# Attention scores against block-placed keys over all 128 rows, in place of 32-row strips

## The chip, the core and the metric

One core of a Trainium2 chip runs the whole program. TensorE multiplies, VectorE (DVE), ScalarE (ACT) and GpSimd (POOL) do the elementwise work, SyncE (SP) issues most transfers. The metric is the device time of one execution in microseconds (us), the median of several runs.

## What is computed

Two layers on 2048 tokens (8 batches of 256) of width 128. Each layer is an attention with 16 heads of 8 columns, a layer norm, a routed feed-forward of experts, and a layer norm. The change lies in the attention alone:

```python
scores = jnp.einsum('bqhd,bkhd->bhqk', q, k) / np.sqrt(hd)     # hd = 8, 16 heads
attn = jax.nn.softmax(scores, axis=-1)
out = jnp.einsum('bhqk,bkhd->bqhd', attn, v).reshape(B, L, D)
return out @ Wo.T + bo
```

The first layer rotates q and k by position (rope); the second has q from x and k, v from a latent of 32 columns.

## The kernel before

**Layout.** A head's query and key are each written as 32 numbers (`aug`: the float16 value and what rounding left over, plus two columns that carry the row's maximum, and zeros). Four heads, numbered q = 0 to 3, stand one above the other on the 128 partitions, 32 rows each; four such groups (j = 0 to 3) make the 16 heads. `QT` holds the transposed queries and `keyT` (a view of the tile `keys`) the transposed keys, both 128 x 4 x 256 float16, two buffers each by the batch's parity.

**Two passes over the scores.** `s1` (line 814) computes scores with queries on the partitions, 128 queries x 2 heads x 256 keys into one PSUM bank per unit u = 0 to 15; VectorE takes the row maxima from it (line 1560). `max_transposes` (line 874) then transposes the queries again with the maximum in their extra columns, ScalarE copies them to `QT2`, and `st` (line 832) computes the transposed scores less the maximum, one head per unit v = 0 to 15. ScalarE's exp (line 1314) writes them to `prob`, and `av` (line 849) multiplies them with the values, four heads into four strips of 32 output partitions; one call is four matmuls (eight records). Both `s1` and `st` use one head's 32 rows per matmul, so a unit is two matmuls of 256 columns, on the row strip q of TensorE's array.

**Order.** Each engine has its order written by hand. `pe_iteration(i)` runs, for u = 0 to 15, `s1` of batch i, and between these `st` and the first `av` of batch i-1, the last `av`, `bt` (line 866), `out_transposes` (883) and `out_product` (890) of batch i-2, `query_transposes` (1054) and `key_transposes` (1065) of batch i+1, and the two halves of the projection `front_proj` (1032, 1033; in the second layer 1039 to 1044 and `front_latent`, 1012) of batch i+2. `soft_units(u)` is the table that says after which u which `st` stands. `s1` writes banks 0 and 1 by turns and waits until VectorE has read the bank two units ago; `st` writes banks 2 and 3 and waits for the exp two units ago. In the order before, the four units that stand together nearly always have four different q. Iterations i = 2 to 5 of each layer hold all of these; 6 lacks the projection, 7 the projection and the transposes, 0 and 1 the later stages.

**Keys.** ScalarE's `keys_evac` (line 1408) copies the transposed keys from bank 6 to `keyT`, two copies of 512 columns a batch. POOL builds `aug` and the rope of the coming batches, and once in the first layer adds the output bias to X (`XB`, line 671). The tile `keys` also serves, at the end of the second layer, as a buffer for two slices of the experts' results.

Of the kernel before, what the change touches and what calls it, by code (L numbers as in the profile page):

```python
# [7 lines left out]
F32 = mybir.dt.float32  # L8
# [55 lines left out]
def program(nc, d):  # L64
    ctx = ExitStack()
    with ctx:
# [3 lines left out]
        def sem(name):  # L70
# [54 lines left out]
        keys = sb("keys", [P, 2 * TOK])  # L125
        keyT = [keys[:, 512 * i:512 * i + 512].bitcast(F16).rearrange("p (j l) -> p j l", j=NJ) for i in range(2)]
# [55 lines left out]
        slice_of = [Y[:, :, :], XB[:, :, :]] + [keys[:, TOK * i:TOK * i + TOK].rearrange("p (t c) -> p t c", c=P)  # L182
                                                for i in range(2)]
# [63 lines left out]
        kt_ready = sem("kt_ready")  # L247
# [396 lines left out]
        def _(pool):  # L644
# [156 lines left out]
        def _(pe):  # L801
            def s1(lay, i, par, u):

                g = i + NB * lay
                qt, jp, q = u // 8, (u % 8) // 4, u % 4
                rows = slice(HP * q, HP * q + HP)
                if u == 0:
                    pe.wait_ge(tq_ready, g + 1)
                if u in (0, 4):
                    pe.wait_ge(kt_ready, 2 * g + u // 4 + 1)  # L810
                if not (isinstance(i, int) and g == 0 and u < 2):
                    pe.wait_ge(s1_used, 16 * g + u - 1)
                for j in range(2):
                    last = nc.tensor.matmul(bank[S1B[u % 2]][:, L * j:L * j + L], QT[par][rows, 2 * jp + j, P * qt:P * qt + P],  # L814
                                            keyT[par][rows, 2 * jp + j, :], start=True, stop=True)
                last.then_inc(s1_done, 1)

            def st(lay, b, par, v):
# [3 lines left out]
                rows = slice(HP * q, HP * q + HP)  # L822
# [71 lines left out]
            def pe_iteration(lay, i, par, soft_on, front_on, tail_on):  # L894
# [5 lines left out]
                if tail_on:  # L900
                    st(lay, i - 2, par, 14)
                    st(lay, i - 2, par, 15)
                for u in range(16):
                    s1(lay, i, par, u)
                    if u == 1 and tail_on:
                        bt(lay, i - 2, 0)
# [5 lines left out]
                    if u == 3 and soft_on:  # L912
                        st(lay, i - 1, nxt, 1)
# [6 lines left out]
                    if u == 3 and tail_on:  # L920
                        av(lay, i - 2, par, 3, 1)
# [6 lines left out]
                    if u == 7 + late and proj_on:  # L928
                        front_proj(lay, i + 2, par, 1)
                    if u in (10, 12) and soft_on:  # L930
                        av(lay, i - 1, nxt, 1, u // 12)
                    if u == 13 and tail_on:
                        out_transposes(lay, i - 2)
                    if u == 13 and front_on:
# [123 lines left out]
            def key_transposes(lay, b, par):  # L1058
                g = b + NB * lay
                pe.wait_ge(aug_ready, g + 1)  # L1060
                if not (isinstance(b, int) and b == 0):
                    pe.wait_ge(kt_ready, 2 * g)
# [243 lines left out]
        def _(act):  # L1306
# [26 lines left out]
            def act_iteration(lay, i, par, soft_on, front_on, tail_on):  # L1333
# [14 lines left out]
                if soft_on:  # L1348
                    max_queries(lay, i)
                    exps(lay, i - 1, (0, 1))  # L1350
                if proj_on and lay == 1:
                    lat_evac(i + 2)
                if tail_on:
                    ot_evac(lay, i - 2, 1)
                if soft_on:
                    exps(lay, i - 1, (2, 3))
                if proj_on:
                    front_evac(lay, i + 2, par, 0)
                if soft_on:
                    exps(lay, i - 1, range(4, 9))  # L1360
                if proj_on:
# [768 lines left out]
```

## Time and profile before

| | us |
|---|---|
| median of 3 runs | 696.43 (696.2 to 698.92) |
| the profiled execution, its own time | 696.43 |
| its span in the trace | 694.3 |
| attention of the first layer, up to its last unit of maxima | about 17 to 140 |
| attention of the second layer, likewise | about 290 to 407 |

The rest is routing and experts, which the change leaves alone. A busy time counts an engine as busy from an instruction's start to its modelled end, so overlapping matmuls can make TensorE look full when its array isn't. In the chain of waits an entry lasts until the next one takes over, so there the length is that of a step, not of an instruction.

### The profile page before, as it was taken

The numbers are of one execution on the slowest core, as the hardware profiler recorded it, in microseconds if no ns is written. First come the engines' busy times: TensorE is split into PE (matmuls) and PEld (weight loads), VectorE is DVE, ScalarE is ACT, GpSimd is POOL, SyncE is SP. The second block draws the span as 40 slices with busy tenths as digits, with TensorE's granted clock in tenths as the row PEclk, the third lists the DMA queues.
The fourth block names the chain that finished last, engine by engine and source line by source line (L and its number), as shares of the span: only waits on it lengthen the run. The fifth ranks groups of instructions, "written<-read, shape, count | busy, mean of one in ns | idle before, by whom it ended". The sixth has DMA issues, their size and how long they took to land.

```text
span 694.3 us, 16586 instructions
## 1 busy us (share of the span) xinstructions
PE 535.6 (77%) x4855; PEld 369.8 (53%) x4856; DVE 449.2 (65%) x1654; ACT 389.6 (56%) x1071; POOL 355.2 (51%) x461
## 2 busy tenths in 40 slices
PE   5679999989114981799999989248988988888980
PEld 2224544445103980444455446137877877888870
DVE  5578998943674424767999964866555555555447
ACT  2048888862101761638999863116666666666663
POOL 3657667150003684652333342335777777777750
PEclk9999999975555996759999995559999999999995
DMA  6602350020100136084130001034454445444563
GB/s 184 168 24 56 101 170 3 1 42 6 19 0 21 49 40 200 17 250 131 34 107 1 2 1 46 16 101 152 163 166 162 151 161 166 162 153 159 168 236 121
DMA packets 66446, 67.94 MB, mean 98 GB/s; under 512 B 17235, under 2 KB 47331, under 8 KB 65862
## 3 DMA queue, kind: packets, MB, share of 16 engines
q1 hardware_dynamic: 57846, 53.25, 23.8%
q0 software_dynamic: 8544, 13.98, 8.3%
q8 instruction: 31, 0.51, 0.3%
q14 instruction: 25, 0.20, 0.1%
HBM read 31.57 MB, written 13.25 MB: 65 GB/s over the span
## 4 chain that ended last, share of the span: by engine, by line
PE 41%; DVE 16%; issue 15%; DMA 10%; POOL 8%; ACT 4%; SPq 3%; DVEq 2%; POOLq 0%; ACTq 0%
PE bank L849 9%; PE bank L832 6%; PE bank L814 5%; DMA prob<-xs,idx_g 4%; POOL prob L720 3%; DMA parts<-rt,idx_s 3%; PE bank L1204 3%; POOL parts L739 2%; PE bank L866 2%; DVE passed L1742 2%; PE bank L1032 2%; ACT prob L1314 2%; PE bank L890 2%; PE bank L1093 1%; PE bank L1044 1%
## 5 line engine op out<-in xcount | busy, mean ns | idle before, releaser
L1560 DVE TENSOR_REDUCE mx<-bank 128x2 f32<-128x512 f32 x256 | 163.4, 686 | 37.8 <-PE bank L814 36.1
L1314 ACT ACTIVATE prob<-bank 128x512 f32<-128x512 f32 x256 | 141.1, 603 | 44.1 <-PE bank L832 20.3
L720 POOL DMA_INDIRECT prob<-xs,idx_g x96 | 93.2, 971 | 86.7 <-DVE idx_g L1960 44.9
L1465 ACT ACTIVATE XT<-bank,prob 128x128 f32<-128x128 f32 x320 | 91.3, 368 | 49.4 <-PE bank L1204 49.4
L1226 PE MATMUL bank<-W,XT 128*128 (+1 forms) x768 | 106.3, 281 | 14.1 <-issue 12.3
L1226 PEld LDWEIGHTS bank<-W,XT 128*128 128x128 f32 x768 | 93.3, 192 | 17.4 <-issue 17.2
L739 POOL DMA_INDIRECT parts<-rt,idx_s x80 | 79.6, 995 | 27.7 <-issue 21.2
L1204 PE MATMUL bank<-rt,prob 128*128 128x128 f32 x640 | 87.4, 280 | 0.0
L849 PE MATMUL bank<-prob,vaug 128*32 128x256 f32 x1024 | 83.8, 418 | 0.0
L814 PE MATMUL bank<-keys,QT 32*128 32x256 f16 x512 | 78.0, 293 | 4.2 <-DVE mx L1560 2.0
L1204 PEld LDWEIGHTS bank<-rt,prob 128*128 128x128 f32 x640 | 79.1, 194 | 1.1
L1458 ACT COPY rt<-bank 128x128 f32<-128x128 f32 x96 | 26.2, 273 | 84.3 <-PE bank L1196 84.1
L832 PE MATMUL bank<-QT,keys 32*128 32x256 f16 x512 | 69.0, 286 | 4.0 <-ACT prob L1314 2.6
L1956 DVE TENSOR_SCALAR_CACHE_REDUCE hit<-bank,slot_at 128x128 f32<-128x128 f32 x96 | 39.9, 415 | 39.7 <-PE bank L1212 34.3
L1985 DVE CAST idx_s<-prob 128x1 int32 (+1 forms) x96 | 14.9, 155 | 70.7 <-DMA parts<-rt,idx_s 40.4
L667 POOL TENSOR_TENSOR vaug<-vraw,ones 128x256 f32<-128x256 f32 x16 | 11.6, 725 | 81.0 <-PE bank L849 81.0
L1196 PE MATMUL bank<-ident,prob 128*128 128x128 f32 x96 | 30.1, 314 | 25.6 <-DMA prob<-xs,idx_g 25.5
L832 PEld LDWEIGHTS bank<-QT,keys 32*128 32x128 f16 x512 | 20.4, 93 | 54.6 <-ACT prob L1314 32.1
L1473 ACT ACTIVATE rt<-bank,gcol 128x128 f32<-128x128 f32 x96 | 36.7, 384 | 6.1 <-DMA parts<-rt,idx_s 3.3
L1975 DVE TENSOR_SCALAR ind<-slot_in,lom 128x128 f16<-128x128 f16 x176 | 39.9, 271 | 0.1
L678 POOL TENSOR_SCALAR mv<-mv 128x2 f32<-128x2 f32 (+2 forms) x10 | 3.5, 350 | 71.1 <-DVE mv L1624 62.1
L814 PEld LDWEIGHTS bank<-keys,QT 32*128 32x128 f16 x512 | 23.1, 94 | 29.6 <-DVE mx L1560 17.0
(270 smaller groups left out, 945.6 us busy)
## 6 DMA issues: line engine op xcount, KB each, us to landing
prob<-W SPq DMA_DIRECT2D x80, 258.0 KB
W<-in_w SPq DMA_DIRECT2D x48, 256.0 KB, 3.5
sum<-zero SPq DMA_DIRECT2D x3, 1024.0 KB, 9.8
xr<-XT SPq DMA_DIRECT2D x12, 128.0 KB, 2.0
xs<-X SPq DMA_DIRECT2D x2, 768.0 KB, 5.7
prob<-xs,idx_g POOLq DMA_INDIRECT x96
parts<-rt,idx_s POOLq DMA_INDIRECT x80, 2.3
XB<-sum SPq DMA_DIRECT2D x1, 1024.0 KB, 5.3
```

The costliest lines, as they stand in the source:

```text
L720: nc.gpsimd.indirect_dma_start(xg[:, q, 0:XW[lay]], None, xs[lay], bass.IndirectOffsetOnAxis(idx_g[:, q:q + 1], 0)).then_inc(gathered[q], 16)
L739: nc.gpsimd.indirect_dma_start(d["parts"], to, slot, None).then_inc(here, 16)
L814: last = nc.tensor.matmul(bank[S1B[u % 2]][:, L * j:L * j + L], QT[par][rows, 2 * jp + j, P * qt:P * qt + P], keyT[par][rows, 2 * jp + j, ...
L832: last = nc.tensor.matmul(st_bank(b, v)[:, L * kt:L * kt + L], keyT[par][rows, j, P * kt:P * kt + P], QT2[rows, j, :], start=True, stop=True)
L849: last = nc.tensor.matmul(bank[OTB][HP * q:HP * q + HP, L * (j % 2):L * (j % 2) + L], vaug[par][:, kt, 4 * j + q, :], prob[:, (4 * j + q) ...
L1204: last = nc.tensor.matmul(bank[2 + s % 2][:, P * f:P * f + P], w1, xsT[:, s % 4, :], start=True, stop=True)
L1226: last = nc.tensor.matmul(slot_bank(6, q), hid[:, q, f, :], w2, start=(lay == 1 and f == 0), stop=(f == NF - 1))
L1314: nc.scalar.activation(prob[:, v % 8, :, :], st_bank(b, v)[:, :], ACT.Exp, scale=SCALE).then_inc(exp_done, 1)
L1465: last = nc.scalar.activation(hid[:, q, f, :], bank[2 + q % 2][:, P * f:P * f + P], (ACT.Gelu_apprx_tanh, ACT.Gelu)[lay], bias=b1)
L1560: nc.vector.tensor_reduce(m_at, bank[S1B[u % 2]][:, :].rearrange("p (j k) -> p j k", j=2), AX.X, ALU.max).then_inc(s1_used, 1)
L1956: nc.vector.tensor_scalar(hit[:, q, :], bank[4 + q][:, 0:P], slot_at[:, at], bank[4 + q][:, P:P + 1], ALU.is_le, ALU.add, accum_out=tok[:, ...
L1975: last = nc.vector.tensor_scalar(ind[:, q, c, :], slot_in[:, :], lom[:, c, bass.ds(j + 6, 1)], None, ALU.is_ge)
```

## The change

**Keys in blocks.** `KB`, 128 x 4 x 4 x 256 float16 and two buffers, takes the place of `keyT`. In block q of group j only the 32 rows of head q are filled; the other 96 rows are zero, written once at the start by POOL. A matmul can then run over all 128 rows with the queries of four heads as they stand: a block picks out its head. `s1` becomes one matmul of 512 columns (two blocks, the same stationary queries); `st` stays two of 256, but over 128 rows.

**Copies.** The keys of heads q = 0, 1 are copied by ScalarE, those of q = 2, 3 by VectorE, each copy 32 partitions x 512: ScalarE has four a batch where it had two, VectorE four where it had none. The semaphore `kt_ready` is split into `kb_act` and `kb_dve`, and TensorE waits for both.

**Order.** The table of `st` units, the places of `av`, of the transposes and of the projection's second half (from u = 7 to u = 12), and the orders of ScalarE and VectorE are written anew.

```diff
 def soft_units(u):
-    return {2: [0], 3: [2], 4: [3], 6: [4, 5], 7: [6], 8: [7], 9: [8], 10: [9], 11: [10], 12: [11],
-            14: [12, 13]}.get(u, [])
+    return {2: [0, 1], 3: [2], 4: [3], 5: [4], 6: [5], 7: [6], 8: [7], 9: [8], 10: [9], 12: [10, 11],
+            14: [12], 15: [13]}.get(u, [])
...
+                nc.gpsimd.memset(KB[i][:, :, :, :].bitcast(I32), 0)
...
-                for j in range(2):
-                    last = nc.tensor.matmul(bank[S1B[u % 2]][:, L * j:L * j + L], QT[par][rows, 2 * jp + j, P * qt:P * qt + P],
-                                            keyT[par][rows, 2 * jp + j, :], start=True, stop=True)
-                last.then_inc(s1_done, 1)
+                nc.tensor.matmul(bank[S1B[u % 2]][:, :], QT[par][:, j, P * qt:P * qt + P],
+                                 KB[par][:, j, 2 * qp:2 * qp + 2, :], start=True, stop=True).then_inc(s1_done, 1)
...
-                                            keyT[par][rows, j, P * kt:P * kt + P], QT2[rows, j, :],
+                                            KB[par][:, j, q, P * kt:P * kt + P], QT2[:, j, :],
...
-                    if u == 7 + late and proj_on:
-                        front_proj(lay, i + 2, par, 1)
...
                     if u == 13 and front_on:
-                        query_transposes(lay, i + 1, nxt)
+                        key_transposes(lay, i + 1, nxt)
...
                     if u == 15 and front_on:
-                        key_transposes(lay, i + 1, nxt)
+                        query_transposes(lay, i + 1, nxt)
...
+                    if u == 12 and proj_on:
+                        front_proj(lay, i + 2, par, 1)
...
+            def keys_evac(lay, b, par, pair):
...
+                for q in range(2, 4):
+                    rows, js = slice(HP * q, HP * q + HP), slice(2 * pair, 2 * pair + 2)
+                    last = nc.vector.tensor_copy(KB[par][rows, js, q, :],
+                                                 half[M6][rows, 2 * L * pair:2 * L * pair + 2 * L].rearrange(
+                                                     "p (j k) -> p j k", j=2))
+                last.then_inc(kb_dve, 1)
```

TensorE, in an iteration with all stages, from the transposes of the maxima to the first half of the projection. Before:

```order
L874 MATMUL bank<-ident_h,aug 128x128 x8
L849 MATMUL bank<-prob,vaug 32x256 x8
L814 MATMUL bank<-keys,QT 128x256 x2
L832 MATMUL bank<-QT,keys 128x256 x2
L814 MATMUL bank<-keys,QT 128x256 x2
L832 MATMUL bank<-QT,keys 128x256 x2
L849 MATMUL bank<-prob,vaug 32x256 x4
L832 MATMUL bank<-QT,keys 128x256 x2
L814 MATMUL bank<-keys,QT 128x256 x2
L832 MATMUL bank<-QT,keys 128x256 x2
L814 MATMUL bank<-keys,QT 128x256 x2
L1032 MATMUL bank<-wqkv,xr 128x384
```

The same place now (872 is `max_transposes`, 847 `av`, 830 `st`, 1029 the projection):

```order
L872 MATMUL bank<-ident_h,aug 128x128 x8
L847 MATMUL bank<-prob,vaug 32x256 x8
L814 MATMUL bank<-KB,QT 128x512
L830 MATMUL bank<-QT,KB 128x256 x4
L814 MATMUL bank<-KB,QT 128x512
L847 MATMUL bank<-prob,vaug 32x256 x4
L830 MATMUL bank<-QT,KB 128x256 x2
L814 MATMUL bank<-KB,QT 128x512
L830 MATMUL bank<-QT,KB 128x256 x2
L814 MATMUL bank<-KB,QT 128x512
L1029 MATMUL bank<-wqkv,xr 128x384
```

The groups between the other stages stay nearly the same; the number of columns per unit does too, but each unit now takes the whole array.

VectorE at the end of such an iteration and the start of the next. Before:

```order
L1602 COPY QT<-bank 128x1024
L1560 TENSOR_REDUCE mx<-bank 128x2 x2
L1542 TENSOR_TENSOR Y<-bank,XB 128x256
L1572 TENSOR_SCALAR mneg<-mx 128x32
L1574 CAST aug<-mneg 128x2x16
L1576 TENSOR_TENSOR aug<-mneg,aug 128x2x16
L1549 BN_STATS stats<-Y 128x6 x2
L1560 TENSOR_REDUCE mx<-bank 128x2 x2
```

Now (1562 the maxima, 1612 the new copies, 1622 the queries, 1544 the output, 1578 to 1582 the maxima's columns):

```order
L1562 TENSOR_REDUCE mx<-bank 128x2 x2
L1612 COPY KB<-bank 32x2x256 x2
L1562 TENSOR_REDUCE mx<-bank 128x2 x2
L1622 COPY QT<-bank 128x1024
L1544 TENSOR_TENSOR Y<-bank,XB 128x256
L1578 TENSOR_SCALAR mneg<-mx 128x32
L1580 CAST aug<-mneg 128x2x16
L1582 TENSOR_TENSOR aug<-mneg,aug 128x2x16
L1612 COPY KB<-bank 32x2x256 x2
L1562 TENSOR_REDUCE mx<-bank 128x2 x2
```

The queries' copy moved behind the last maxima, the statistics to the middle of the next iteration, and two pairs of key copies came in.

## Rows read from the trace of the kernel before

**Rows 1.** The page: busy time of each engine, and the chain's shares by engine.

```profile
PE 535.6 (77%) x4855; PEld 369.8 (53%) x4856; DVE 449.2 (65%) x1654; ACT 389.6 (56%) x1071; POOL 355.2 (51%) x461
...
PE 41%; DVE 16%; issue 15%; DMA 10%; POOL 8%; ACT 4%; SPq 3%; DVEq 2%; POOLq 0%; ACTq 0%
```

**Rows 2.** Busy time by stretch: PE, PEld, DVE, ACT, POOL, granted clock, DMA.

```profile
80.00:100.00 20.00, 19.67 (x248) 10.30 (x242) 18.00 (x41) 17.81 (x39) 13.78 (x24) 1.00 0.80 228
```

**Rows 3.** Chain of waits, one full iteration: start, length, step.

```profile
85.75 0.49 PE bank L874 x8
86.25 1.00 PE bank L849 x16
...
87.65 0.61 ACT prob L1314
...
89.34 0.84 PE bank L1032 x2
90.18 0.16 PE bank L1033
90.34 0.44 PE bank L866 x4
...
96.36 0.37 PE bank L883 x2
96.73 0.45 PE bank L1054 x8
...
97.56 0.64 PE bank L890 x4
...
98.65 0.57 PE bank L849 x8
...
99.76 0.59 PE bank L866 x4
100.35 0.48 PE bank L874 x8
```

**Rows 4.** TensorE's instructions in order of time, one group of four score units.

```profile
87.18 0.28 PE L814 MATMUL bank<-keys,QT 32*128 32x256 f16 x1
87.19 0.28 PE L832 MATMUL bank<-QT,keys 32*128 32x256 f16 x1
87.19 0.28 PE L814 MATMUL bank<-keys,QT 32*128 32x256 f16 x1
87.20 0.28 PE L832 MATMUL bank<-QT,keys 32*128 32x256 f16 x1
...
87.52 0.64 PE L849 MATMUL bank<-prob,vaug 128*32 128x256 f32 x8
```

**Rows 5.** Groups by line and form, 60 to 140 us: busy, mean ns.

```profile
L1408 ACT COPY keys<-bank 128x512 f16<-128x512 f16 x10 | 5.9, 589 | 0.0
...
L1602 DVE COPY QT<-bank 128x1024 f16<-128x1024 f16 x5 | 3.5, 691 | 0.5
```

**Rows 6.** Chain of waits, last iterations of the first layer's attention.

```profile
114.94 0.48 PE bank L874 x8
...
128.43 0.45 PE bank L874 x8
...
140.38 0.25 DVE aug L1574
```

**Rows 7.** Chain of waits, a full iteration of the second layer.

```profile
322.47 0.45 PE bank L874 x8
...
336.94 0.47 PE bank L874 x8
```

**Rows 8.** POOL's instructions in order of time, first layer, iteration 0.

```profile
34.33 4.50 POOL L671 TENSOR_TENSOR XB<-X,bo 128x2048 f32<-128x2048 f32 x1
```

**Rows 9.** Chain of waits at the same place.

```profile
36.39 2.49 DVE mneg L1572
```

**Rows 10.** Busy time by stretch, second layer's iteration 1 (columns as in rows 2).

```profile
309.00:312.00 3.00, 3.00 (x15) 1.50 (x14) 1.83 (x3) 2.44 (x5) 3.00 (x8) 0.50 0.76 215
```

More of the change, by code:

```diff
@@ L123, in program @@
         QT = [sb(f"QT{i}", [P, NJ, L], F16) for i in range(2)]
-        keys = sb("keys", [P, 2 * TOK])
-        keyT = [keys[:, 512 * i:512 * i + 512].bitcast(F16).rearrange("p (j l) -> p j l", j=NJ) for i in range(2)]
+        KB = [sb(f"KB{i}", [P, NJ, 4, L], F16) for i in range(2)]
         QT2 = sb("QT2", [P, NJ, L], F16)
@@ L181, in program @@
         sum_of = [Y[:, :, :], XB[:, :, :], own_sum]
-        slice_of = [Y[:, :, :], XB[:, :, :]] + [keys[:, TOK * i:TOK * i + TOK].rearrange("p (t c) -> p t c", c=P)
-                                                for i in range(2)]
+        slice_of = [Y[:, :, :], XB[:, :, :]] + [KB[i][:, :, :, :].rearrange("p a b c -> p (a b c)").bitcast(F32)
+                                                .rearrange("p (t c) -> p t c", c=P) for i in range(2)]
         n_slice = sb("n_slice", [P, 4], I32)
@@ L1350, in act_iteration @@
                     exps(lay, i - 1, (0, 1))
+                if tail_on:
+                    ot_evac(lay, i - 2, 1)
                 if proj_on and lay == 1:
                     lat_evac(i + 2)
-                if tail_on:
-                    ot_evac(lay, i - 2, 1)
                 if soft_on:
-                    exps(lay, i - 1, (2, 3))
+                    exps(lay, i - 1, range(2, 8))
                 if proj_on:
@@ L1359, in act_iteration @@
                 if soft_on:
-                    exps(lay, i - 1, range(4, 9))
-                if proj_on:
-                    front_evac(lay, i + 2, par, 1)
-                if soft_on:
-                    exps(lay, i - 1, (9, 10, 11))
+                    exps(lay, i - 1, (8, 9))
                 if tail_on:
@@ L1407, in keys_evac @@
                     act.wait_ge(st_done, 16 * (g - 2) + 8 * pair + 8)
-                nc.scalar.copy(keyT[par][:, 2 * pair:2 * pair + 2, :],
-                               half[M6][:, 2 * L * pair:2 * L * pair + 2 * L]).then_inc(kt_ready, 1)
+                for q in range(2):
+                    rows, js = slice(HP * q, HP * q + HP), slice(2 * pair, 2 * pair + 2)
+                    last = nc.scalar.copy(KB[par][rows, js, q, :],
+                                          half[M6][rows, 2 * L * pair:2 * L * pair + 2 * L].rearrange(
+                                              "p (j k) -> p j k", j=2))
+                last.then_inc(kb_act, 1)
             def front_evac(lay, b, par, t):
@@ L1565, in dve_iteration @@
                         norm(lay, i - 2, 1)
+                    if u == 11 and i > 2:
+                        output_statistics(lay, i - 3)
                     if u == 13 and front_on:
+                        keys_evac(lay, i + 1, nxt, 0)
+                    if u == 15 and front_on:
                         q_evac(lay, i + 1, nxt)
@@ L1595, in dve_last @@
                         norm(lay, i - 1, 0)
+            def keys_evac(lay, b, par, pair):
+                g = b + NB * lay
+                dve.wait_ge(tk_done, g + 1)
+                if not (isinstance(b, int) and g < 2):
+                    dve.wait_ge(st_done, 16 * (g - 2) + 8 * pair + 8)
+                for q in range(2, 4):
+                    rows, js = slice(HP * q, HP * q + HP), slice(2 * pair, 2 * pair + 2)
+                    last = nc.vector.tensor_copy(KB[par][rows, js, q, :],
+                                                 half[M6][rows, 2 * L * pair:2 * L * pair + 2 * L].rearrange(
+                                                     "p (j k) -> p j k", j=2))
+                last.then_inc(kb_dve, 1)
             def q_evac(lay, b, par):
```

49 lines of the change are left out of this document (28 added, 21 removed).

## The prediction, made before the changed kernel ran

> **What bounds the kernel now.** I read the page first for the balance of the engines, then the busy times of one stretch in the middle of an attention, then the chain of waits through one full iteration, then TensorE's instructions in order of time. The page says that TensorE is the busiest engine and carries the largest part of the chain [rows 1]. In the stretch from 80 to 100 us it is busy 19.67 of 20 us, VectorE 18.00, ScalarE 17.81, POOL 13.78, at a granted clock of 1.00, the 2.4 GHz level [rows 2]. So the attention is close to balanced, with TensorE ahead. A busy TensorE proves little, though, so the chain has to be read: from one step of the maxima's transposes to the next it takes 100.35 - 85.75 = 14.6 us, and nearly all steps on it are TensorE's; the exp of 0.61 us at 87.65 is one of the few of another engine [rows 3]. A full iteration of the second layer takes the same, 336.94 - 322.47 = 14.5 us [rows 7].
>
> What each step costs on TensorE, from that chain: maxima's transposes 0.48; a lone `av` call 0.57, two in a row 1.00, so 0.50 each; the projection 0.84 + 0.16 per half; `bt` 0.59 behind scores and 0.44 behind the projection; `out_transposes` 0.37; the query's transposes 0.45 (the key's are the same eight instructions); `out_product` 0.64 [rows 3]. All steps but the scores: 0.48 + 1.00 + 6 x 0.57 + 2 x 1.00 + 0.59 + 0.44 + 0.37 + 2 x 0.45 + 0.64 = 9.84 us. The scores and the waits around them therefore have 14.6 - 9.84 = 4.8 us for 32 units, 0.15 us a unit.
>
> How can that be? A column of two-byte numbers costs 0.16 us / 384 by the bias matmul at 90.18 [rows 3], so a unit of 512 columns should take 0.213 us. The instructions in order of time answer: four matmuls of four different row strips start at 87.18, 87.19, 87.19 and 87.20, and the next stage starts at 87.52 [rows 4]. Eight matmuls, 2048 columns, went through in 0.34 us; one behind the other they need 0.85. The strips work side by side, two matmuls deep (0.213 us), plus 0.13 us around the group.
>
> **What the change does, part by part.**
>
> *The scores in full rows (removes the concurrency).* Every unit now holds the whole array, so 32 units cost 32 x 0.213 = 6.83 us in series. With the other steps unchanged an iteration takes TensorE 9.84 + 6.83 = 16.7 us. Between units and `av` calls the layout still changes, from full rows to four column strips. The trace shows what a step costs on entry to an `av`: 0.57 - 0.50 = 0.07 us, already in the sum; on leaving one it shows 0.13 around a strip group. There are 7 places where scores or another stage follow an `av`; I take 0.07 for each, the nearer kind of change, 0.5 us together, so 17.2 us: **+2.6 us an iteration**. Lower bound: nothing on leaving, `av` at 0.50 throughout and `bt` at 0.44, since no row strips stand ahead of them: 16.7 - 0.4 - 0.15 = 16.1, +1.5. Upper bound: 0.13 seven times and half a microsecond of waits for VectorE or ScalarE that no row shows: 18.1, +3.5.
>
> *Fewer instructions.* `s1` has half the matmuls and weight loads. The loads run ahead beside other matmuls; I cost it at nothing, since columns and not instructions set the length.
>
> *VectorE's four key copies.* The trace has no 32 x 512 copy of this kind. Nearest above is the queries' copy, 1024 columns at 691 ns [rows 5]; half of it is 346 ns. So four cost 1.4 to 2.8 us an iteration. I take 1.6, as fixed parts don't halve. VectorE's load now is 18.00 / 20 x 14.6 = 13.1 us [rows 2]; it becomes 14.7 (14.5 to 15.9), under 17.2. TensorE's new length covers it. Without that cover it would be a bound of its own at about 14.7, so even free matmuls could not win. Behind the second pair of copies waits the first maximum of the next iteration, and behind that TensorE's third `s1`; meanwhile TensorE has `st` units, `bt`, the transposes and two `av` calls, 0.43 + 0.44 + 0.48 + 1.00 us and more, to do. I see the wait as covered.
>
> *ScalarE's two extra copies.* 2 x 0.589 = 1.2 us [rows 5], on a load of 17.81 / 20 x 14.6 = 13.0 [rows 2]: 14.2 at most, covered too. The waits for exps that the chain now shows become rarer, because units come further apart; that gain is in the sum, since I took no wait into the 17.2.
>
> *Iterations 6 and 7.* Iteration 6 takes 128.43 - 114.94 = 13.5 us [rows 6] without a projection. After: TensorE 17.2 - 2.0 = 15.2, VectorE 14.7; I take 15.3, +1.8. In iteration 7 it is 140.38 - 128.43 = 12.0 us from the transposes to the second of the maxima's three closing steps [rows 6]. After, TensorE's own list from the transposes to the last `s1` is 17.2 - 2.0 - 0.9 (no transposes of keys and queries) less what stands outside that stretch (`out_product`, three `st`, one `av`, `bt`, two `s1`: 0.64 + 0.64 + 0.57 + 0.44 + 0.43) = 11.6 us; a last maximum, the output and two small steps add 1.4: 13.0, +1.0.
>
> *Iterations 0 and 1.* They run largely at half clock: in the second layer's iteration 1 the grant is 0.50, the 1.2 GHz level, with TensorE busy 3.00 of 3.00 us [rows 10]. There serial units cost double, but only 16 or 30 of them stand there and VectorE's maxima or loads pace much of it. I take +0.9 for each iteration 1 and +1.5 for the second layer's iteration 0 (bounds 0 and +3 each). In the first layer's iteration 0 something is gained: the step `mneg` on VectorE takes 2.49 us [rows 9] while POOL runs the 4.50 us bias sum from 34.33 [rows 8]. The projection's second half now comes five units later, so the rope and the bias sum behind it start some 3 us later, and `mneg` gets done ahead of it: I take -1.5 (0 to -2.3).
>
> *The start.* POOL's two zero fills come before anyone computes, and TensorE's first products wait for their inputs and the bias anyway. A few tenths of extra key copies before the first `s1` vanish in the wait for the first load. Nothing.
>
> *Sum.* Eight full iterations 8 x 2.6 = 20.8; iterations 6: 3.6; iterations 7: 2.0; iterations 1: 1.8; iterations 0: 0.0. Together +28.2 us on the span of 694.3, so 722.5; with the 2.1 us that the profiled execution has beyond its span, **724.6 us**. That execution equals the median of 696.43, so it is the forecast for the median.
>
> **The rivals.**
>
> *Layout changes are what costs (faster than before).* If a change between row strips, full rows and column strips stalls TensorE by much more than I read, the new order gains: before there are 21 changes in an iteration by TensorE's order, now 14, as scores next to transposes or projections no longer change anything. At 0.13 us [rows 4] seven fewer give 0.9 us against the 2.1 of columns that are added. To break even the 9.84 us of other steps would have to fall to 14.6 - 6.83 = 7.8; it decides when a lone `av` falls from 0.57 to about 0.35 and the others in proportion. At 7.4 the time is 696.4 - 8 x 0.4 = 693. Against it: two `av` in a row, with no change between them, still take 0.50 each [rows 3]. Chance 0.04. The Trainium skill, page "TensorEngine Tiling (Array Packing)", section Key Properties, says that changing the tiling mode drains TensorE, and that is the rule that speaks for this change; the 0.07 and 0.13 us here agree with a drain, though with a short one.
>
> *The clock rises sooner.* Full rows might count for more than strips, so that iterations 0 and 1, at half clock now [rows 10], run at full. VectorE's 14.7 us stay as a floor, so at most some 2.5 us come back in each: -7, 717.6 us. Nothing in the profile shows what the grant answers to. Chance 0.10.
>
> *VectorE becomes the bound.* If its copies cost as much as the 691 ns row each, it has 15.9 us, and with maxima that come in bursts the waits no longer hide: some 18.2 us an iteration, +1.0 on eight and as much again in iterations 6 and 7: 735 us. For it: at the seam of two iterations VectorE has queries, output, maxima's steps and copies in a row. Chance 0.13.
>
> *The change does nothing measurable,* because waits that I counted as part of the scores' 4.8 us vanish and overlap returns elsewhere: 697 us. The lower bound of 16.1 us speaks against it. Chance 0.03.
>
> **How the numbers follow.** The forecast as worked out has 0.70. Its own bounds, +1.5 and +3.5 an iteration with the small terms along, reach from about 711 to 735. The clock's case lies inside; VectorE's case at the upper end. I set the range at 709 to 737. A measurement of this kernel can tell 0.5% from no change, 3.5 us. Faster by more than that 0.04, within it 0.03, slower 0.93.
>
> **What would show it.** In the trace after, matmuls of `s1` start at least 0.21 us apart at full clock and never four within 0.02 us; a full iteration, by the starts of the maxima's transposes, takes 16.1 to 18.1 us; VectorE and ScalarE are less busy in share although they do more; the chain in the attention is nearly all TensorE. Lone `av` calls at 0.35 us would show the first rival, a grant of 1.00 in the second layer's iterations 0 and 1 the second, long entries of the maxima (1562) in the chain the third. I am wrong if an iteration stays under 15.5 us.

## The result, and the profile after

| | before | after |
|---|---|---|
| median, us | 696.32 (694.80 to 698.92, 4 runs) | 715.73 (714.72 to 717.56, 4 runs) |
| ratio to before | | 1.030, interval 1.026 to 1.034 |
| profiled execution: its time, span | 696.43, 694.3 | 721.07, 719.2 |
| full iteration, first layer | 14.6 | 17.46 |
| full iteration, second layer | 14.5 | 17.25 |

Slower, by 19.4 us; 724.6 was forecast. The profiled execution of after lies 5.3 us above its median, so what follows compares stretches of the two traces and not their ends. A length "from transposes to transposes" is the distance between the starts of two steps `max_transposes` in the chain.

The page of after, the lines that answer to [rows 1]:

```profile
PE 555.2 (77%) x4599; PEld 401.1 (56%) x4600; DVE 486.6 (68%) x1718; ACT 413.2 (57%) x1103; POOL 358.7 (50%) x463
...
PE 41%; DVE 19%; issue 16%; DMA 9%; POOL 8%; SPq 3%; ACT 2%; DVEq 1%; POOLq 0%; ACTq 0%
```

TensorE has 256 instructions fewer and is busy 20 us longer; VectorE is busy 37 us longer, and its share of the chain rose from 16 to 19%.

TensorE's instructions of after in order of time, scores between `bt` and an `av` (line 814 is `s1`, 830 `st`, 847 `av`; columns: start, duration, engine, line, operation, operands):

```profile
100.49 0.38 PE L830 MATMUL bank<-QT,KB 128*128 128x256 f16 x2
100.70 0.38 PE L814 MATMUL bank<-KB,QT 128*128 128x512 f16 x1
100.92 0.38 PE L830 MATMUL bank<-QT,KB 128*128 128x256 f16 x2
101.14 0.38 PE L814 MATMUL bank<-KB,QT 128*128 128x512 f16 x1
```

One unit of 512 columns starts every 0.21 to 0.22 us. Before, four units stood side by side in 0.34 us [rows 4]; now they take 0.86.

The chain of waits of after through one full iteration (start, length, step), which answers to [rows 3]:

```profile
95.05 0.62 PE bank L872 x8
95.67 1.00 PE bank L847 x16
96.67 0.39 PE bank L814
...
99.41 0.65 PE bank L1029 x2
...
100.21 0.44 PE bank L864 x4
...
104.17 0.22 PE bank L881 x2
...
107.94 0.42 DVE KB L1612
...
108.37 0.43 DVE KB L1612
...
109.44 0.68 DVE mx L1562
110.12 0.60 DVE QT L1622
110.72 0.33 DVE Y L1544
111.05 0.80 DVE mneg L1578
...
112.51 0.62 PE bank L872 x8
```

From 95.05 to 107.19 every step is TensorE's. Then the chain goes over VectorE for 5.3 us: two key copies, the last maxima, the queries' copy, the output, `mneg`. I call this stretch the seam. Before, nearly all steps there were TensorE's too [rows 3]. Is TensorE idle in the seam? Busy time of after by stretch (columns as in [rows 2]), the seam and then the whole iteration:

```profile
107.19:112.51 5.32, 5.04 (x53) 2.90 (x50) 5.12 (x11) 4.70 (x10) 4.11 (x7) 1.00 0.11 29
95.05:112.51 17.46, 17.18 (x157) 9.30 (x157) 15.53 (x34) 14.26 (x30) 9.64 (x17) 1.00 0.77 216
```

By the busy time it is not: 17.18 of 17.46 us. Both engines are close to the bound at once, TensorE with its serial columns and VectorE by the order of its work in the seam. The same stretch of before, in the same view:

```profile
85.75:100.35 14.60, 14.27 (x176) 7.13 (x174) 13.01 (x30) 12.80 (x28) 9.65 (x17) 1.00 0.75 217
```

VectorE grew by 2.5 us an iteration. Of this 1.7 are the four key copies; the groups by line and form of after (60 to 140 us; busy, mean ns of one) give those, and a surprise, `mneg`, which took 189 ns on average before:

```profile
L1612 DVE COPY KB<-bank 32x512 f16<-32x512 f16 x18 | 7.7, 426 | 0.4
...
L1578 DVE TENSOR_SCALAR mneg<-mx 128x32 f32<-128x32 f32 x4 | 3.5, 876 | 0.0
```

All of this is the first layer. In a full iteration of the second the chain of after is TensorE's alone, in the seam too, and `mneg`, with no POOL work beside it, takes 0.17 us. The iteration by stretch, then `mneg` in it:

```profile
351.84:369.10 17.26, 17.23 (x164) 10.30 (x162) 14.88 (x34) 14.65 (x31) 5.53 (x10) 1.00 0.17 51
```

```profile
367.97 0.17 DVE L1578 TENSOR_SCALAR mneg<-mx 128x32 f32<-128x32 f32 x1
```

So there VectorE's copies are covered, as the prediction had it. Stretch by stretch, from the steps' starts in the two traces:

| stretch | before | after | measured | forecast |
|---|---|---|---|---|
| start to the second batch's transposes, layer 1 | 56.45 | 60.13 | +3.7 | -0.6 |
| four full iterations, layer 1 | 58.5 | 69.8 | +11.3 | +10.4 |
| iteration 6, layer 1 | 13.5 | 15.6 | +2.1 | +1.8 |
| iteration 7, layer 1, to its closing step | 12.0 | 12.8 | +0.9 | +1.0 |
| from there to the first routing step (`passed`) | 40.2 | 31.0 | -9.3 | 0 |
| from there to the second layer's first transposes | 125.8 | 126.9 | +1.1 | +1.5 |
| iteration 1, layer 2 | 15.9 | 18.3 | +2.4 | +0.9 |
| its second to its eighth transposes, layer 2 | 84.3 | 98.0 | +13.7 | +13.2 |
| tail of layer 2, to the routing | 27.7 | 21.9 | -5.8 | 0 |
| routing and experts of layer 2 | 260.0 | 264.8 | +4.7 | 0 |

The sum is the 24.9 us between the spans. The last row had no term, and no run took it apart. From the second layer's first routing step to the end the four other kernels with `KB` take 261.3 to 264.8 us and the six others with `keyT` 259.0 to 262.8 (after 264.4, before 259.3, by the start of `top`), so it can be scatter, a cost of `KB` there, or both. The iterations came out as worked out, a little above. Two things were not in the sum: the start lost time instead of gaining some, and the tails (what runs once the last maxima are taken) gave 15 us back.

The tails, busy time by stretch, first after and then before:

```profile
165.00:168.00 3.00, 2.62 (x28) 1.39 (x29) 1.01 (x3) 1.12 (x3) 3.00 (x5) 1.00 0.00 0
174.00:177.00 3.00, 3.00 (x42) 1.75 (x41) 1.21 (x4) 1.35 (x4) 0.00 (x0) 1.00 0.17 27
```

```profile
150.00:153.00 3.00, 2.72 (x22) 0.46 (x14) 0.35 (x1) 0.69 (x2) 2.05 (x3) 0.50 0.00 0
159.00:162.00 3.00, 3.00 (x20) 1.58 (x19) 0.60 (x2) 1.59 (x4) 0.73 (x1) 0.50 0.00 0
```

In both, TensorE is busy 2.6 to 3.0 of 3 us. Before, it does so at a granted clock of 0.50, 20 matmuls in the second stretch; after, at 1.00, 42. Here, while the last batch's `st` units run, which stand apart by the exps, the grant falls with strips and stays with full rows.

The start, chain of waits of after, then POOL's row beside it:

```profile
36.52 0.78 DVE mneg L1578
37.31 4.48 DVE aug L1580
```

```profile
37.20 4.49 POOL L672 TENSOR_TENSOR XB<-X,bo 128x2048 f32<-128x2048 f32 x1
```

The bias sum did move 2.9 us later [rows 8], and `mneg` did get through ahead of it. But the next instruction, the cast to `aug` that takes 0.25 us elsewhere, then took 4.48: the whole of the sum. It begins 0.11 us after POOL's. Before, `mneg` had met the sum's last 2.4 us only [rows 8, 9]. The Trainium skill, page "SBUF — State Buffer", section "SBUF: two separate sides", describes an exclusive lock on a port pair shared by VectorE and GpSimd, held for a whole instruction. The two rows agree with it: they end within 0.1 us of each other, at 41.8 and 41.7.

### The profile page after: what moved, and what is told of

Same layout as the page of the kernel before. It is cut to its first block, busy times and chain, and to the rows that moved or that the text cites. A ratio compares the mean times of both kernels' runs of the same rounds, so it can differ in the third digit from the quotient of the medians.

```text
span 719.2 us, 16215 instructions
## 1 busy us (share of the span) xinstructions
PE 555.2 (77%) x4599; PEld 401.1 (56%) x4600; DVE 486.6 (68%) x1718; ACT 413.2 (57%) x1103; POOL 358.7 (50%) x463
## 4 chain that ended last, share of the span: by engine, by line
PE 41%; DVE 19%; issue 16%; DMA 9%; POOL 8%; SPq 3%; ACT 2%; DVEq 1%; POOLq 0%; ACTq 0%
PE bank L847 8%; PE bank L814 8%; PE bank L830 7%; DMA prob<-xs,idx_g 4%; POOL prob L721 4%; PE bank L1202 4%; DMA parts<-rt,idx_s 2%; DVE mx L1562 2%; DVE passed L1762 2%; POOL parts L740 2%; PE bank L1224 2%; PE bank L864 1%; DMA KB<-parts 1%; PE bank L1029 1%; PE bank L1041 1%
## 5 line engine op out<-in xcount | busy, mean ns | idle before, releaser
L1562 DVE TENSOR_REDUCE mx<-bank 128x2 f32<-128x512 f32 x256 | 166.5, 686 | 34.7 <-PE bank L814 31.7
L1224 PE MATMUL bank<-W,XT 128*128 (+1 forms) x768 | 107.7, 284 | 13.2 <-issue 11.7
L814 PE MATMUL bank<-KB,QT 128*128 128x512 f16 x256 | 100.6, 408 | 9.4 <-DVE QT L1622 3.9
L1224 PEld LDWEIGHTS bank<-W,XT 128*128 128x128 f32 x768 | 94.6, 194 | 16.8 <-issue 16.4
L830 PE MATMUL bank<-QT,KB 128*128 128x256 f16 x512 | 91.3, 279 | 0.0
L1202 PE MATMUL bank<-rt,prob 128*128 128x128 f32 x640 | 89.7, 285 | 0.0
L1202 PEld LDWEIGHTS bank<-rt,prob 128*128 128x128 f32 x640 | 81.5, 199 | 1.1
L847 PE MATMUL bank<-prob,vaug 128*32 128x256 f32 x1024 | 77.2, 389 | 0.0
L830 PEld LDWEIGHTS bank<-QT,KB 128*128 128x128 f16 x512 | 44.0, 99 | 40.7 <-issue 15.9
L814 PEld LDWEIGHTS bank<-KB,QT 128*128 128x128 f16 x256 | 25.5, 101 | 42.5 <-DVE mx L1562 30.2
L1408 ACT COPY KB<-bank 32x512 f16<-32x512 f16 x64 | 36.7, 573 | 5.9 <-PE bank L1063 4.1
```

Source lines behind the costliest of these rows:

```text
L814: nc.tensor.matmul(bank[S1B[u % 2]][:, :], QT[par][:, j, P * qt:P * qt + P], KB[par][:, j, 2 * qp:2 * qp + 2, :], start=True, stop=True).t ...
L847: last = nc.tensor.matmul(bank[OTB][HP * q:HP * q + HP, L * (j % 2):L * (j % 2) + L], vaug[par][:, kt, 4 * j + q, :], prob[:, (4 * j + q) ...
L1202: last = nc.tensor.matmul(bank[2 + s % 2][:, P * f:P * f + P], w1, xsT[:, s % 4, :], start=True, stop=True)
L1224: last = nc.tensor.matmul(slot_bank(6, q), hid[:, q, f, :], w2, start=(lay == 1 and f == 0), stop=(f == NF - 1))
L1562: nc.vector.tensor_reduce(m_at, bank[S1B[u % 2]][:, :].rearrange("p (j k) -> p j k", j=2), AX.X, ALU.max).then_inc(s1_used, 1)
```

## The experiments

My theory was the prediction's: the serial columns lengthen the iteration, and the order and the copies are covered. Its rival: the order and the copies at the seam do it. For the tails: full rows keep the granted clock up, against no such effect. Intervals are those of the ratio to the kernel before, run on the same chip.

**e1: the new order and the split copies, scores in strips again.**

```diff
-                nc.tensor.matmul(bank[S1B[u % 2]][:, :], QT[par][:, j, P * qt:P * qt + P],
-                                 KB[par][:, j, 2 * qp:2 * qp + 2, :], start=True, stop=True).then_inc(s1_done, 1)
+                for j in range(2):
+                    last = nc.tensor.matmul(bank[S1B[u % 2]][:, L * j:L * j + L],
+                                            QT[par][rows, 2 * jp + j, P * qt:P * qt + P],
+                                            KB[par][rows, 2 * jp + j, q, :], start=True, stop=True)
+                last.then_inc(s1_done, 1)
...
-                                            KB[par][:, j, q, P * kt:P * kt + P], QT2[:, j, :],
+                                            KB[par][rows, j, q, P * kt:P * kt + P], QT2[rows, j, :],
```

> The changed kernel with the scores' matmuls put back to 32-row strips (two matmuls of 256 columns per unit, reading the filled rows of the key blocks); the new order, the new blocks and all key copies stay. Theory (the loss is the strips' concurrency, order and copies are covered or nearly so): groups of four units go through in about 0.35 us again, a full iteration falls from 17.4 to what VectorE needs with its four copies, 14.9 to 15.3 us, and the tails of both attentions fall back to half clock; about 704 us (700 to 708). Rival (the new order and the copies are what costs, through waits at the seam of two iterations): a full iteration stays above 16.5 us, 712 us or more.

Measured: 734.48 us (728.32 to 739.12), 1.054 of before (1.048 to 1.060); a full iteration 17.40 us, 16.8 in the second layer. The rival was right, and more than right: without a single full-row score the kernel is slower than after. Its chain shows who waits:

```profile
93.26 0.42 DVE KB L1617
...
94.16 1.29 DVE mx L1567 x2
95.45 0.60 DVE QT L1627
...
96.38 0.70 DVE mneg L1583
```

What follows: an iteration near 17.4 us doesn't by itself prove the serial columns. In the first layer order and copies reach it alone.

**e6: the new order alone** (strips, `keyT` and ScalarE's two copies as before). Part of the edit, against after:

```diff
-                for q in range(2):
-                    rows, js = slice(HP * q, HP * q + HP), slice(2 * pair, 2 * pair + 2)
-                    last = nc.scalar.copy(KB[par][rows, js, q, :],
...
-                last.then_inc(kb_act, 1)
+                nc.scalar.copy(keyT[par][:, 2 * pair:2 * pair + 2, :],
+                               half[M6][:, 2 * L * pair:2 * L * pair + 2 * L]).then_inc(kb_act, 1)
...
-                    if u == 13 and front_on:
-                        keys_evac(lay, i + 1, nxt, 0)
```

> The kernel before with the new order alone: strips, the old key tile, one ScalarE copy of 128 partitions per pair, no key copies on VectorE. Theory A (VectorE's four key copies, most of them at the seam of two iterations, made the 17.4 us of the run with strips and new order): a full iteration falls to 15.0 to 15.7 us; about 712 us with the tails at half clock. Theory B (the new order itself costs, as it holds VectorE's maxima back in places): a full iteration stays at 16.5 us or more; about 728 us.

Measured: 724.21 us (719.62 to 726.95), 1.038 (1.032 to 1.043), a full iteration 16.76 us. The iteration is the one of B, the time lies between A's and B's, nearer B's. The order alone costs 2.2 us an iteration, and the start is later too: the second batch's transposes stand at 62.8 us, not 56.5. Its chain at the seam:

```profile
93.14 0.68 DVE mx L1561
93.82 0.60 DVE QT L1604
94.42 0.33 DVE Y L1543
94.75 0.88 DVE mneg L1575
```

The queries' copy now stands between the last maxima and `mneg`, and `mneg` itself takes 0.88. From the start of the last maxima to the transposes at 96.28 it is 3.1 us in which TensorE can only work off what it has. That need not be the whole of the 2.2: with the same matmuls TensorE's busy time rose from 14.27 to 16.14 us an iteration, so strips may also stand side by side less often in this order. And in the second layer, where nothing holds `mneg`, e6 takes 16.55. No run parts the two.

**e7: the split copies alone** (strips, the old order, ScalarE two and VectorE two copies per pair of groups, into `keyT`). VectorE's part of the edit:

```diff
+                for q in range(2, 4):
+                    rows = slice(HP * q, HP * q + HP)
+                    last = nc.vector.tensor_copy(keyT[par][rows, 2 * pair:2 * pair + 2, :],
+                                                 half[M6][rows, 2 * L * pair:2 * L * pair + 2 * L])
+                last.then_inc(kb_dve, 1)
```

> The kernel before, strips and old order, with each pair's keys copied by four copies of 32 partitions as in the change, two by ScalarE and two by VectorE (the first two behind the last maxima, the others behind the closing steps). Theory A: VectorE's 1.7 us more and the later seam bring a full iteration to 16.3 us or more, about 718 us. Theory B (copies covered, the order costs): 14.9 to 15.3 us, 700 to 704 us.

Measured: 723.17 us (721.65 to 724.74), 1.039 (1.034 to 1.044); iterations of 16.0 and then 16.74 us, 15.9 and 16.65 in the second layer: the iteration of A, the time 5 us above it. In the chain one pair of copies stands between the maxima and the output, another ahead of the next maxima; the first of each pair:

```profile
88.19 0.42 DVE keys L1615
...
90.24 0.42 DVE keys L1615
```

All four, 1.70 us, are on the chain. VectorE was busy only 14.96 of 16.74 us there, TensorE 15.08: no engine is full, and still the copies cost what they last.

**e8: full rows, the old order, ScalarE makes all eight key copies.**

```diff
+                for q in range(4):
+                    rows, js = slice(HP * q, HP * q + HP), slice(2 * pair, 2 * pair + 2)
+                    last = nc.scalar.copy(KB[par][rows, js, q, :],
```

> The kernel before with full rows for all scores and key blocks, but the old order and all eight key copies a batch on ScalarE (2.9 us more a batch there, about 16 of 17 us), none on VectorE. Theory (units in series take TensorE 16.7 us an iteration whatever the order): a full iteration of 16.7 to 17.8 us, tails at full clock: 708 to 720 us. Rival (columns in series are hidden behind other waits, and only order and copies cost): an iteration under 15.7 us, 690 us or less.

Measured: 745.93 us (742.34 to 747.80), 1.069 (1.064 to 1.075), a full iteration 19.5 us. This was none of the cases expected. Meant to take VectorE out of the question, it made a new wait: the copies stand ahead of the exps and of `QT2` on ScalarE. Its chain:

```profile
75.59 0.58 ACT KB L1407
...
77.27 0.59 ACT prob L1311
77.87 0.45 ACT KB L1407
...
80.10 0.59 ACT QT L1322
...
80.74 0.39 PE bank L829 x2
```

It says nothing on the floor, but shows that a copy of a quarter of the partitions lasts as long (0.58) as one of all of them (0.59, [rows 5]).

**e9 and e10: full rows alone, and with the new order.** The matmuls run over all 128 rows of `keyT`, unblocked, so the scores of four heads are summed; the exp has scale 0, so that every probability is one. Neither kernel computes the attention. ScalarE makes its two old copies. The edit of e9:

```diff
-                for j in range(2):
-                    last = nc.tensor.matmul(bank[S1B[u % 2]][:, L * j:L * j + L], QT[par][rows, 2 * jp + j, P * qt:P * qt + P],
-                                            keyT[par][rows, 2 * jp + j, :], start=True, stop=True)
-                last.then_inc(s1_done, 1)
+                nc.tensor.matmul(bank[S1B[u % 2]][:, :], QT[par][:, 2 * jp, P * qt:P * qt + P],
+                                 keyT[par][:, 2 * jp:2 * jp + 2, :], start=True, stop=True).then_inc(s1_done, 1)
...
-                                            keyT[par][rows, j, P * kt:P * kt + P], QT2[rows, j, :],
+                                            keyT[par][:, j, P * kt:P * kt + P], QT2[:, j, :],
...
-                                         scale=SCALE).then_inc(exp_done, 1)
+                                         scale=0.0).then_inc(exp_done, 1)
```

> Full rows alone: the kernel before, old order and old key copies, with s1 as one matmul of 128 rows x 512 columns and st over 128 rows, read from the old key tile, so that four heads' scores are summed in each; the exp has scale 0, so every probability is one and nothing else depends on the scores. No instruction's shape or place differs otherwise. Theory (columns in series set a floor of 16.7 us an iteration on TensorE): a full iteration of 16.7 to 17.5 us with tails at full clock; 702 to 712 us. Rival (order and copies alone make the change slow; serial columns fit into TensorE's waits): under 15.5 us, 690 us or less.

> As the run before (summed scores, exp with scale 0), but in the new order: the change without its key copies. With strips this order took 16.76 us an iteration, and with VectorE's and ScalarE's extra copies 17.40. Theory (TensorE's series is a floor of 16.7, the seam adds what VectorE does alone): 16.8 to 17.3 us, tails at full clock, 705 to 712 us. Rival (full rows cost nothing in this order, the copies all): 16.76 us or less. A full iteration above 17.4 us would say that copies cost nothing beside full rows.

Measured: e9 701.03 us (699.26 to 703.02), 1.009 (1.006 to 1.012), a full iteration 16.69 us; e10 700.45 us (698.08 to 706.86), 1.011 (1.006 to 1.015), a full iteration 17.24 us. The iterations came as expected, and the tails ran at full clock, as expected too; the times are lower than expected, by 1.0 and 4.6 us. e10 reaches its first transposes at 35.4 us where before needs 40.0, which the expectations had not. And these kernels have other data behind the attention: from the last `passed` to the second layer's first transposes e9 takes 96.8 us where before takes 100.5. So their times are not used here, only their stretches inside an attention. e9 by stretch, a full iteration of the first layer and one of the second:

```profile
89.65:106.34 16.69, 16.69 (x159) 9.66 (x157) 13.25 (x30) 13.03 (x29) 9.65 (x17) 1.00 0.60 165
...
335.94:352.98 17.04, 17.04 (x165) 10.41 (x163) 13.25 (x30) 13.42 (x29) 5.54 (x10) 1.00 0.39 115
```

TensorE is busy all of both, and its chain has no other engine. In the first layer that is 9.84 + 6.83 = 16.67, the prediction's sum before its 0.5 for leaving an `av`, but by two errors that cancel. Some steps of e9's chain:

```profile
91.10 0.32 PE bank L813
91.42 0.22 PE bank L830 x2
...
93.62 0.65 PE bank L1030 x2
...
101.94 0.22 PE bank L881 x2
...
103.47 0.45 PE bank L888 x4
```

Behind full rows the projection takes 0.65 where it took 0.84 behind strips, `out_transposes` 0.22 where 0.37, `out_product` 0.45 where 0.64 [rows 3]. With all of these the steps other than scores are 9.13 us, not 9.84. A unit that follows an `av` takes 0.32 or 0.33, not 0.22: 0.11 more in six places, 0.66 together. (The seventh `av` has a projection behind it, which takes 0.84 there too and is in the 9.13.) That makes 6.83 + 0.66 = 7.49 of the 7.56 that are left of 16.69.

**e2 and e3: the tails.** e2 is after, with strips in the last batch's `st` alone:

```diff
+                rows = slice(HP * q, HP * q + HP) if last_batch(b) else slice(0, P)
...
-                                            KB[par][:, j, q, P * kt:P * kt + P], QT2[:, j, :],
+                                            KB[par][rows, j, q, P * kt:P * kt + P], QT2[rows, j, :],
```

e3 is before, with full rows there alone: POOL, which is free by then, copies the last batch's keys into zeroed blocks in the unused half of `keys`.

```diff
-                    last = nc.tensor.matmul(st_bank(b, v)[:, L * kt:L * kt + L],
-                                            keyT[par][rows, j, P * kt:P * kt + P], QT2[rows, j, :],
+                    at = slice(P * kt, P * kt + P)
+                    k_in = KL[:, j, q, at] if last_batch(b) else keyT[par][rows, j, at]
+                    q_in = QT2[:, j, :] if last_batch(b) else QT2[rows, j, :]
+                    last = nc.tensor.matmul(st_bank(b, v)[:, L * kt:L * kt + L], k_in, q_in,
...
+                for q in range(4):
+                    rows = slice(HP * q, HP * q + HP)
+                    nc.gpsimd.tensor_copy(KL[rows, :, q, :], keyT[1][rows, :, :]).then_inc(kl_ready, 1)
```

> The changed kernel with strips only in the last batch's st units of each layer, which run in the attention's tail; all else full rows. Theory (full rows hold the granted clock in the tail): the grant falls to 0.50 there as it did before, the first layer's tail (last closing step of the maxima to the first count of the selection) goes from 31 back to about 40 us, the second layer's by some 6: about 730 us (724 to 732). Rival (the tails kept the clock for another reason, such as where the stage fell in time): no change, 716 us.

> The kernel before with full rows for the last batch's st units alone: idle GpSimd copies that batch's keys into zeroed blocks during iteration 7 (four copies per layer). Theory (full rows hold the clock in the tail): grant 1.00 through most of both tails, first tail 40 to about 31 us, second 6 less: about 682 us (679 to 687). Rival (the clock depends on what ran before the tail, full rows in all iterations): 696 us or a little more for GpSimd's copies.

Measured: e2 728.27 us (726.19 to 730.47), 1.049 (1.044 to 1.054), that is 12.5 above after. e3 681.00 us (679.77 to 682.33), 0.980 (0.976 to 0.985), that is 14 below before, with the iteration unchanged at 14.6. Both tails of e3 by stretch, then the second tail of e2:

```profile
153.00:156.00 3.00, 3.00 (x34) 1.93 (x32) 1.45 (x5) 1.45 (x4) 0.96 (x2) 1.00 1.15 226
406.00:409.00 3.00, 3.00 (x32) 2.19 (x33) 1.73 (x6) 1.36 (x3) 0.96 (x2) 1.00 0.39 101
```

```profile
445.00:448.00 3.00, 3.00 (x18) 1.71 (x18) 0.85 (x3) 0.00 (x0) 0.24 (x1) 0.50 0.02 5
```

From the last batch's maxima transposes to the first `passed` the first tail takes 30.0 to 30.3 us in every trace with full rows there (after, e3, e4, e5, e8, e9, e10), and 37.0 to 39.5 with strips (before 39.5, e1 37.0, e6 37.6, e7 38.6). There is one exception: in e2's own trace the first tail took 30.6 at a grant of 1.00, and only the second fell. In the second tail the grant stayed at 1.00 while scores ran in all seven with full rows and fell in all five with strips. So with strips the fall is likely, not certain, and the 30.6 says that what costs the time is the clock, not the strips as such.

**e4 and e5: the bias sum later.** POOL's sum goes behind its work for the second batch, in e4 on after, in e5 on e3.

```diff
-                stream_and_bias(lay)
+                if lay == 1:
+                    stream_and_bias(lay)
                 pool_iteration(lay, 1, 1)
...
+                if lay == 0 and isinstance(i, int) and i == 1:
+                    stream_and_bias(lay)
```

> The changed kernel with GpSimd's 4.5 us bias sum of the first layer moved behind the building of batch 2's queries and keys, away from the closing steps of iteration 0's maxima. Theory (the bias sum holds up VectorE's small copy, 4.47 us where it takes 0.24): those steps end at about 38 instead of 42.5 us, the second iteration starts 4.5 us earlier: about 711.5 us, ratio to the changed kernel 0.994. Rival (the second iteration then waits for something else, or meets a lower clock for longer): 714 to 716 us.

> The kernel before with full rows for the last batch's st units, as in the third run, and the first layer's bias sum moved behind the building of batch 2's queries and keys. Theory: the closing step of 2.49 us in iteration 0 falls to some 0.2 us and the next iteration starts 2 us earlier: about 679 us. Rival (that time is lost again in iteration 1, which waits for loads or GpSimd): 681 us.

Measured: e4 712.47 us (710.97 to 717.16, 6 runs), 1.027 (1.023 to 1.031); the first maxima's transposes start at 38.74 instead of 42.58, and the cast takes 0.70. By the trace 3.5 us are still there at the second batch; the medians differ by 3.3, though the two intervals overlap. e5 678.69 us (677.12 to 681.17, 6 runs), 0.975 (0.971 to 0.979): **the fastest version, 18.2 us below the runs of before beside it (696.87) and 37.0 below after.** VectorE's row and POOL's in its start, in order of time:

```profile
35.95 0.18 DVE L1588 TENSOR_SCALAR mneg<-mx 128x32 f32<-128x32 f32 x1
```

```profile
42.77 4.52 POOL L674 TENSOR_TENSOR XB<-X,bo 128x2048 f32<-128x2048 f32 x1
```

`mneg` has its 0.18 us back, and the sum, of the same length, meets nothing that TensorE waits for. In the trace the second batch's transposes stand at 53.53 us, in e3's at 56.14; the intervals of e3's and e5's ratios overlap, so the times alone don't show this gain.

## Why the prediction came out as it did

The three parts of the change, put in one after another by either path, from 14.60 us an iteration in the first layer, and below it from 14.49 in the second:

| full rows first | | order first | |
|---|---|---|---|
| + full rows (e9) | 16.69, +2.09 | + new order (e6) | 16.76, +2.16 |
| + new order (e10) | 17.24, +0.55 | + split copies (e1) | 17.40, +0.64 |
| + split copies (after) | 17.46, +0.22 | + full rows (after) | 17.46, +0.06 |
| *second layer:* + full rows (e9) | 17.04, +2.55 | + new order (e6) | 16.55, +2.06 |
| + new order (e10) | 17.10, +0.06 | + split copies (e1) | 16.79, +0.24 |
| + split copies (after) | 17.26, +0.16 | + full rows (after) | 17.26, +0.47 |

In the first layer each part alone costs about 2 us; together they cost 2.9. They don't add: TensorE's serial columns and VectorE's seam fill the same time.

- **Sign and size of a full iteration.** Forecast +2.6 (17.2), measured +2.86 (17.46) and +2.77 (17.26), inside the bounds. In the second layer it came by the way forecast. In the first it was partly luck: the forecast gives all of 17.2 to TensorE's columns, where e9 measures 16.69, and nothing to order and copies, which add 0.77 there. Units start 0.21 us apart and never four at once, as it said.
- **The columns as the cause.** Right for the larger part, shown by e9: 16.69 and 17.04, with TensorE busy throughout. In the first layer the term was 0.5 too large: the steps beside the scores fell by 0.7, held at 9.84 in the sum, and leaving an `av` costs 0.11, not 0.07, for a unit.
- **"TensorE's new length covers it" for VectorE's copies, and the new order costed at nothing: this step failed in the first layer.** The copies' size was right (1.70 us for four, 1.6 taken), the cover was not. I set VectorE's busy sum, 14.7, beside TensorE's 17.2. e6 and e7 show that with strips order and copies each cost 2.1 us an iteration while VectorE is busy 13.76 and 14.96. Under full rows 0.55 and 0.22 of this stay visible. What I left out was the path between the last maxima and their transposes: the first pair of copies and the queries' copy moved into or ahead of it, and POOL's rope fell beside `mneg`. The wait that I did look at, behind the second pair, was covered: after 95.05 the chain is TensorE's. In the second layer, with the same copies and order but no rope, order and copies add 0.06 and 0.16. That points to `mneg` (0.88 beside the rope, 0.17 without) as the larger part of the first layer's 0.77; no run moved the rope alone.
- **ScalarE's two extra copies covered.** As forecast in after, which has 14.26 us of ScalarE in an iteration; e8 shows how little more breaks it.
- **The start: "`mneg` gets done ahead of it: I take -1.5": failed.** `mneg` did, and the cast behind it took the whole sum. The stretch cost 3.7 us where -0.6 was forecast. Moving the sum clear (e4) gives 3.5 of them back in the trace.
- **Second layer's iteration 1:** +2.4, not +0.9. It goes with the granted clock, which differs between executions: after took 18.3 us at a mean grant of 0.81, e4 17.0 at 0.90 and e2 15.4 at 1.00, with the same code there (before 15.9 at 0.75).
- **Iterations 6 and 7:** +2.1 and +0.9 against +1.8 and +1.0.
- **The tails had no term: the step with the largest error.** They gave back 9.3 + 5.8 = 15 us. The rival on the clock had the right mechanism and missed the place where it pays most: it looked for a higher grant in iterations 0 and 1 and priced it at -7. In the second layer's iteration 1 the mean grant was 0.81 to 1.00 in the six traces with full rows in the iterations and 0.59 to 0.80 in the six with strips; e9 and e10 are 1.0 and 1.5 us shorter there than before and e6, at 1.00 against 0.75 and 0.78. In after the profiled execution kept little of it. e3 shows the tail's share alone, -14 us on a kernel whose iterations are as before. That the tails of before run at 0.50 with TensorE busy stood in its trace; the prediction didn't look there.

So 724.6 was 8.9 too high, within the range. By the table the start gave +4.3 over its term, iteration 1 +1.5, the full iterations and iterations 6 and 7 of both layers together +1.6 and the join -0.4; the tails took 15.1 off, and the last row added 4.7: 3.4 below in the profiled execution. The other 5.3 us, by which it exceeds the median, can't be placed for certain. The iterations and their cause were foreseen in the main; that the total fell within the range also rests on the tails' 15 us and the misses of the start, iteration 1 and the last row, which pull against each other.

The first rival (cheap changes of layout) is excluded, since a lone `av` still takes 0.57. The third (VectorE as the bound) had the right place in the first layer, but 17.46 us in place of its 18.2.

## What to carry to other kernels

Before an engine's extra work is called covered by a sum of busy times, walk the path from its last producer to the one who waits, instruction by instruction: 1.7 us of copies cost 2.1 us although VectorE was idle 1.8 of 16.7. Before concurrent strips are given up, count columns in series, and ask separately for each stretch whether the strips bring speed or only a lower granted clock: here strips pay in the full iterations and full rows in the tails, and the fastest kernel uses both. A long POOL instruction with SBUF operands should be placed where VectorE has no short step that others wait for.

## What the runs showed of the hardware that was not expected

- **The grant.** In the last batch's `st` units, interleaved with the same exps, the granted clock fell to 0.50 with strips in nine of ten tails and stayed at 1.00 with full rows in all fourteen: 7 to 9 us in the first tail, 5.8 in the second.
- **What leaving an `av` costs.** A unit of full rows behind column strips takes 0.11 us more than behind another. The Trainium skill, page "TensorEngine Tiling (Array Packing)", section Key Properties, says that a change of the tiling mode drains TensorE. The 0.11 us of e9 agrees with such a drain; no run shows that it is all of it.
- **VectorE behind POOL.** A cast of 32 columns, 0.25 us elsewhere, took 4.48 us beside POOL's 4.49 us sum, and `mneg` went from 0.19 to 0.88 us where POOL's rope ran beside it.
- **Steps shorten behind full rows.** The projection 0.84 to 0.65, `out_product` 0.64 to 0.45, `out_transposes` 0.37 to 0.22, at the same clock.
- **Fewer partitions don't shorten ScalarE's copy.** 512 columns take 0.57 to 0.58 us from 32 partitions and 0.59 from 128. VectorE's copy of 512 columns from 32 partitions takes 0.43, that of 1024 from 128 takes 0.69.
